# Down projection in a quantised gated FFN: high-part matmuls first, separate waits for the high and low parts

## The chip, the core and the metric

The kernel runs on one core of a Trainium2 chip. The core has five engines that run their own instruction streams and meet only through semaphores: TensorE (matmuls, weight loads), VectorE, ScalarE, GpSimd and SyncE, beside 16 DMA engines. The metric is the device time of one execution in microseconds (us); the median of three runs is given, and one further execution was taken with the profiler.

## What is computed

One layer with cross-attention and a gated feed-forward part (FFN), on x of 8 x 256 rows and 256 columns. The FFN, to which the change belongs, quantises its activations and weights and dequantises them at once; shortened:

```python
def act_qdq(x):                       # 16-bit steps from the maximum over the whole tensor
    scale = jnp.maximum(jnp.max(jnp.abs(x)) / qmax, 1e-12)
    return jnp.clip(jnp.round(x / scale), -qmax - 1.0, qmax) * scale
...
x = act_qdq(x)
up = act_qdq(x @ lpbq_dequant(w_up).T)
gate = act_qdq(x @ lpbq_dequant(w_gate).T)
sig = fixed_qdq_u16(jax.nn.sigmoid(gate))
gate = act_qdq(gate * sig)
o = act_qdq(gate * up)
return o @ lpbq_dequant(w_down).T
...
x = x + jnp.tanh(g_xattn[0]) * _L0_xattn_ref(_layernorm(x, axis=-1), ctx_1024, ...)
x = x + jnp.tanh(g_ffn[0]) * _L0_ffn_ref(_layernorm(x, axis=-1), ...)
```

The width of x is 256, the inner width of the FFN is 768. Each `act_qdq` needs the maximum over all rows before a single value can be rounded, so the FFN is a chain of stages with a global maximum between them.

## The kernel before

The 2048 rows are columns of the FFN's tiles. The inner width is cut into six tiles of 128 (`FT` = 6, index `ft`), so |gate| and |up| are 128 x 6 x 2048. The last stages, which the change touches, are these.

**Rounding and product (profile from 213 to 237 us).** For each tile `ft` the rounded magnitude of the gated value (`hq_of[ft]`, 16-bit integers, scaled by `FH`) and of the up value (`uq_abs`) are multiplied by VectorE (L1300), which keeps each tile's maximum in `row_max` and counts `o_done`. ScalarE makes the six `uq_abs` (`up_abs`, L593) and the rounded tiles 1 to 4 (`silu_abs`, L597, counted in `hq_done`); its order is written out by hand: up 0 to 3, silu 1, 2, up 4, silu 3, up 5, silu 4. VectorE rounds tiles 0 and 5 itself (`silu_int`, L1288); tile 5 reuses the buffer of tile 0, so it is rounded after the first product is done, ahead of the product of tile 3. After the sixth product the maximum goes over the partitions through TensorE (`maxima_to_all(4)`), and the scale `FO` of the product follows.

**Down projection (237 us to the end).** The 2048 rows are cut into eight chunks of 256 (`c` = 0 to 7, `OC`), each of two halves of 128 (`tt`). The product is rounded with `FO` to 16 bits (`oq`, ScalarE L612), given its sign (VectorE: `sign_bits`, `sign`, `signed`), and split into two fp16 parts, since fp16 can't hold 16 bits: the high part `o16[0]` is a copy of the signed value to fp16, the low part `o16[1]` is what remains (`low_product`, L1340). For chunk 0 VectorE makes both parts in halves (L1366, L1368; counted in `oh_first`, `ol_first`), for chunks 1 and 2 in whole chunks (L1374, L1340), and from chunk 3 (`FIRST_C`) the high part is ScalarE's (`product_high`, L618); `oh_done` and `ol_done` count the chunks. The weights have a high and a low part too (`wdT[0]`, `wdT[1]`). TensorE adds three products for each of the six tiles, high by high, high by low and low by high (`PASSES`): 18 matmuls of 128 x 256 for a half, 36 for a chunk, all through the helper `passes` (L653). Before each chunk it waits until the chunk's low part is done. The four result buffers `y_ps` are reused from chunk 4 on, after VectorE has scaled what is in them (`scale_down`, L1347, `ys_done`). In VectorE's loop over chunks 3 to 7 the order is: sign chunk c, sign bits of chunk c + 1, scale down chunk c - 3, low part of chunk c. GpSimd adds the scaled chunks 0 to 5 to the output in memory by DMA; the last two are added on chip (L1355, L1357) and stored by SyncE, half by half scaled.

**TensorE's warming matmuls.** Between the stages TensorE issues matmuls with no use (`keep_busy`, L648) while it waits: 52 (`BUSY_PRODUCT`), then nine (`BUSY_TILE`) after the fourth and nine after the fifth product, and 20 (`BUSY_DOWN`) between the transpose of the last maximum and chunk 0.

Of the kernel before, what the change touches and what calls it, by code (L numbers as in the profile page):

```python
# [17 lines left out]
P = 128  # L18
# [3 lines left out]
FT = F // P  # L22
NT = B * TT
N = B * S
# [3 lines left out]
HALF = N // 2  # L28
LAST_C = B - 2
FIRST_C = 3  # L30
OC = TT * P
# [4 lines left out]
TINY = 1e-12  # L36
SIG_STEPS = 65536.0
WARM_START, WARM_CONTEXT, WARM_FIRST, WARM_XQ, WARM_GATE = 30, 6, 6, 35, 16
BUSY_UP, BUSY_GATED, BUSY_PRODUCT, BUSY_TILE, BUSY_DOWN = 10, 8, 52, 9, 20
SIGN_BIT, ONE16 = -0x8000, 0x3C00  # L40
MASKED = -1e30
MASK_FLOOR = -1e29
# [12 lines left out]
def build(nc, x, ctx_in, mask, g_attn, g_ffn, w_q, w_kv, w_o, w_gate, w_up, w_down, out):  # L55
    f32, f32r, f16, bf16 = mybir.dt.float32, mybir.dt.float32r, mybir.dt.float16, mybir.dt.bfloat16
    i16, u16, u8 = mybir.dt.int16, mybir.dt.uint16, mybir.dt.uint8
    ALU, ACT, AX = mybir.AluOpType, mybir.ActivationFunctionType, mybir.AxisListType
# [7 lines left out]
    with ExitStack() as keep:  # L66
        def sb(name, shape, dt, stack=keep):
            return stack.enter_context(nc.sbuf_tensor(name, shape, dt))

        def sem(name):  # L70
            return keep.enter_context(nc.semaphore(name))
# [12 lines left out]
        wdT = [sb(f"wdT{k}", [P, FT, D], f16) for k in range(2)]  # L84
# [31 lines left out]
        SX, IX, SXQ, SG, IG, SGS, SU, SH, IU, IH, UFAC, HFAC, FH, SHU, SHUQ, SO, IO, FO, SOT, TOP = (sc[:, k:k + 1] for k in range(20))  # L116
# [40 lines left out]
        g_sb = sb("g_sb", [P, FT, N], f32)  # L157
# [7 lines left out]
        o16 = [u_sb[:, k * (FT // 2):(k + 1) * (FT // 2), :].bitcast(f16).rearrange("p f n -> p (f n)")  # L165
               .rearrange("p (f n) -> p f n", f=FT) for k in range(2)]
# [9 lines left out]
        hq_of = hq_abs + spare + hq_abs[0:1]  # L176
# [5 lines left out]
        y_ps = [a[:, :, :].rearrange("p (t h) m -> p t (h m)", t=TT)[:, :, 0:D] for a in s_ps] + [a[:, :, 0:D] for a in pair]  # L182
# [22 lines left out]
        s = {n: sem(n) for n in names}  # L205
# [207 lines left out]
        def _(act):  # L413
# [162 lines left out]
            with act.Fori(0, FT // 2) as i:  # L576
                for k in range(2):
                    ft = 2 * i + k
# [11 lines left out]
            def up_abs(ft):  # L590
                if ft >= len(uq_abs):
                    act.wait_ge(s["o_done"], ft - len(uq_abs) + 1)
                act.activation(uq_abs[ft % len(uq_abs)], u_sb[:, ft, :], ACT.Abs, scale=f_up[:, ft:ft + 1]).then_inc(s["uq_abs_done"], 1)  # L593

            def silu_abs(ft):

                act.activation(hq_of[ft], g_sb[:, ft, :], ACT.Identity, scale=FH).then_inc(s["hq_done"], 1)  # L597

            act.wait_ge(s["u_scaled"], 1)
            for ft in range(4):  # L600
                up_abs(ft)
            act.wait_ge(s["h_scaled"], 1)
            silu_abs(1)
            silu_abs(2)
            up_abs(4)
            silu_abs(3)
            up_abs(5)
            silu_abs(4)

            def product_int(c, k):  # L610

                act.activation(oq[k], g_sb[:, :, bass.ds(c * OC, OC)], ACT.Identity, scale=FO).then_inc(s["oq_done"], 1)  # L612
# [24 lines left out]
        def _(pe):  # L637
# [9 lines left out]
                for _ in range(n):  # L647
                    pe.matmul(bank[4], ident16[:, :], wdT[0][:, 0:TT, :].rearrange("p f n -> p (f n)"), start=True, stop=True)  # L648

            def passes(dst, pairs, start=True):  # L650

                for n, (w, r) in enumerate(pairs):
                    mm = pe.matmul(dst, w, r, start=start and n == 0, stop=n == len(pairs) - 1)  # L653
                return mm

            PASSES = ((0, 0), (0, 1), (1, 0))

            def step(i, b, project, score, attend, between=None):
# [82 lines left out]
                if project:  # L741
                    at_least(pe, "ctxT_done", u + 1)
                    if isinstance(u, int):
                        pe.wait_ge(s["wk_lo"], 1)
                    for ot in range(CT):
                        mm = passes(slot[1][:, ot * M:(ot + 1) * M], [(wkv[e][:, ct, ot * P:(ot + 1) * P], ctxT[f][:, ct, :])
                                                                      for ct in range(CT) for e, f in PASSES])
                    mm.then_inc(s["k_ready"], 1)
                    at_least(pe, "lnT_done", u + 1)
                    if isinstance(u, int):  # L750
                        pe.wait_ge(s["wq_lo"], 1)
                    for ot in range(CT):
                        mm = passes(q_ps[:, ot * S:(ot + 1) * S], [(wq[e][:, ct, ot * P:(ot + 1) * P], lnT[f][:, ct, :])
                                                                   for ct in range(CT) for e, f in PASSES])
                    mm.then_inc(s["q_ready"], 1)
                if between:
                    between()
                if attend:
                    at_least(pe, "outT_done", u - 1)
                    if not project:  # L760
                        at_least(pe, "x1_done", u - 1)
                    for tt in range(TT):
                        mm = passes(slot[0][:, tt * D:(tt + 1) * D], [(outT[e][:, ct, tt * P:(tt + 1) * P], wo[f][:, ct, :])
                                                                      for ct in range(CT) for e, f in PASSES])
                    mm.then_inc(s["y_ready"], 1)
# [175 lines left out]

            def down(c):
                if c:
                    pe.wait_ge(s["ol_done"], c + 1)
                if c >= 4:
                    pe.wait_ge(s["ys_done"], c - 3)
                for tt in range(TT):
                    if c == 0:
                        pe.wait_ge(s["ol_first"], tt + 1)
                    cols = slice(c * OC + tt * P, c * OC + (tt + 1) * P)  # L950
                    passes(y_ps[c % 4][:, tt, :], [(o16[a][:, ft, cols], wdT[e][:, ft, :])
                                                   for ft in range(FT) for a, e in PASSES]).then_inc(s["down_ready"], 1)

            for c in range(B):
                down(c)
# [3 lines left out]
        def _(dve):  # L959
            steps = [0]  # L960

            def then(ins):

                steps[0] += 1
                ins.then_inc(s["dve_step"], 1)
                dve.wait_ge(s["dve_step"], steps[0])
# [317 lines left out]
            then(dve.tensor_tensor(FH, SGS, IH, ALU.mult))  # L1284
            dve.sem_inc(s["h_scaled"], 1)

            def silu_int(ft):
                then(dve.tensor_scalar(hq_of[ft], g_sb[:, ft, :], FH, None, ALU.mult))  # L1288

            silu_int(0)  # L1290
            then(dve.tensor_tensor(SHU, SH, SU, ALU.mult))
            dve.tensor_scalar(SHUQ, SHU, 1.0 / ACT_MAX, None, ALU.mult)
            for ft in range(FT):
                if ft == 3:
                    dve.wait_ge(s["o_done"], 1)
                    silu_int(5)
                if 0 < ft < FT - 1:
                    dve.wait_ge(s["hq_done"], ft)
                dve.wait_ge(s["uq_abs_done"], ft + 1)
                dve.tensor_tensor_reduce(g_sb[:, ft, :], hq_of[ft], uq_abs[ft % len(uq_abs)], 1.0, 0.0, ALU.mult, ALU.max, row_max[:, ft:ft + 1]) \  # L1300
                    .then_inc(s["o_done"], 1)
# [133 lines left out]
```

## Time and profile before

| | |
|---|---|
| median of three runs | 280.98 us (280.54 to 281.22) |
| profiled execution | 282.36 us |
| its span, first to last instruction | 280.5 us |
| TensorE matmuls, weight loads busy | 90%, 64% |
| VectorE busy | 81% |
| ScalarE busy | 68% |
| GpSimd busy | 41% |
| mean granted TensorE clock | 0.976 |

Busy shares are means over stages that are limited by different engines: a busy share of TensorE also holds the warming matmuls. The chain of work that ended last is the view to begin with; the stages are then read in the timeline, one engine at a time, where a row gives its start, its length, and in brackets the idle time of the engine before it and who ended it. Matmul rows overlap a little, as their ends include the drain. The granted clock is 1.00 at 2.4 GHz and 0.50 at 1.2 GHz.

### The profile page before, as it was taken

The numbers are of one execution on the slowest core, as the hardware profiler recorded it, in microseconds if no ns is written. First come the engines' busy times: TensorE is split into PE (matmuls) and PEld (weight loads), VectorE is DVE, ScalarE is ACT, GpSimd is POOL, SyncE is SP. The second block draws the span as 40 slices with busy tenths as digits, with TensorE's granted clock in tenths as the row PEclk, the third lists the DMA queues.
The fourth block names the chain that finished last, engine by engine and source line by source line (L and its number), as shares of the span: only waits on it lengthen the run. The fifth ranks groups of instructions, "written<-read, shape, count | busy, mean of one in ns | idle before, by whom it ended". The sixth has DMA issues, their size and how long they took to land.

```text
span 280.5 us, 5071 instructions
## 1 busy us (share of the span) xinstructions
PE 252.8 (90%) x1874; PEld 178.3 (64%) x1874; DVE 226.6 (81%) x394; ACT 190.2 (68%) x340; POOL 113.7 (41%) x101
## 2 busy tenths in 40 slices
PE   5896999999999999986999999998985888979995
PEld 5875797969797979575755554443432333658884
DVE  3779798799896776787768554599999899999983
ACT  3455765867989967576256646999999991545730
POOL 4546061617779996102120740699602200001230
PEclk9798999999999999998899999999999999979999
DMA  6894101010100000000500000000000991001675
GB/s 235 247 358 174 41 0 40 0 37 0 37 1 1 1 0 0 0 2 20 207 2 0 0 0 0 4 0 1 0 0 7 200 209 35 0 0 11 76 100 118
DMA packets 10146, 15.18 MB, mean 54 GB/s; under 512 B 912, under 2 KB 6032, under 8 KB 10128
## 3 DMA queue, kind: packets, MB, share of 16 engines
q0 software_dynamic: 1728, 4.72, 10.2%
q1 hardware_dynamic: 7856, 9.44, 10.0%
q10 hardware_dynamic: 544, 0.79, 0.8%
q8 instruction: 10, 0.16, 0.2%
q14 instruction: 8, 0.07, 0.1%
HBM read 8.13 MB, written 3.67 MB: 42 GB/s over the span
## 4 chain that ended last, share of the span: by engine, by line
PE 52%; DVE 20%; ACT 18%; issue 6%; DMA 2%; POOL 1%; ACTq 0%; DVEq 0%
PE pair L653 21%; PE s_ps L653 14%; PE pair L671 4%; ACT xqT L593 4%; PE s_ps L707 3%; PE pair L738 3%; ACT u_sb L582 2%; ACT w_in L597 2%; ACT prob L464 2%; DVE smax L1043 2%; PE pair L643 2%; DMA wkv_sb<-in_L_xattn_Wkv 2%; DVE g_sb L1300 2%; PE s_ps L702 1%; PE pair L725 1%
## 5 line engine op out<-in xcount | busy, mean ns | idle before, releaser
L653 PE MATMUL s_ps<-xqT,w_in 128*128 128x512 f16 (+1 forms) x240 | 54.2, 379 | 1.5 <-ACT u_sb L582 1.4
L653 PEld LDWEIGHTS s_ps<-xqT,w_in 128*128 128x128 f16 (+1 forms) x240 | 22.9, 98 | 29.3 <-issue 3.4
L464 ACT ACTIVATE prob<-s_ps,neg_max 128x256 f32<-128x256 f32 x64 | 29.7, 489 | 5.9 <-DVE neg_max L1047 5.9
L307 POOL TENSOR_TENSOR prob<-prob,inv_sum 128x1024 f32<-128x1024 f32 x14 | 26.5, 1896 | 16.7 <-DVE inv_sum L1052 16.7
L648 PE MATMUL pair<-wdT,ident 128*128 128x512 f16 x116 | 26.2, 379 | 4.1 <-DVE row_max L1300 2.4
L371 POOL TENSOR_SCALAR gq<-g_sb,f_gate,ones 128x1024 int16<-128x1024 f32 x12 | 23.1, 1942 | 13.0 <-DVE f_gate L1243 13.0
L393 POOL DMA_DIRECT2D out_x<-w_in x6 | 5.2, 873 | 49.0 <-DVE w_in L1347 49.0
L648 PEld LDWEIGHTS pair<-wdT,ident 128*128 128x128 f16 x116 | 11.3, 99 | 17.8 <-DVE row_max L1300 3.4
L327 POOL TENSOR_TENSOR w_nat<-w_nat,blk 128x1536 f32<-128x1536 f32 x6 | 16.7, 2792 | 8.7 <-DVE xq L1212 8.5
L1043 DVE TENSOR_REDUCE smax<-s_ps 128x4 f32<-128x1024 f32 x16 | 19.5, 1220 | 0.6 <-PE s_ps L707 0.4
L653 PE MATMUL s_ps<-wdT,u_sb 128*128 128x256 f16 x144 | 17.9, 289 | 2.0 <-DVE u_sb L1340 2.0
L314 POOL TENSOR_TENSOR rstd<-var_eps,minus_half 128x2 f32<-128x2 f32 x8 | 5.6, 697 | 32.0 <-DVE var_eps L1005 32.0
L653 PEld LDWEIGHTS s_ps<-wdT,u_sb 128*128 128x128 f16 x144 | 14.7, 103 | 5.1 <-DVE u_sb L1340 2.3
L555 ACT ACTIVATE g_sb<-s_ps 128x512 f32<-128x512 f32 x16 | 9.5, 597 | 11.1 <-PE s_ps L653 10.9
L1221 DVE TENSOR_REDUCE chunk_max<-g_sb (+1 forms) x3 | 10.1, 3353 | 8.4 <-ACT g_sb L555 8.4
L707 PEld LDWEIGHTS s_ps<-kT,qT 64*128 64x128 f32 x192 | 12.4, 186 | 6.8 <-issue 6.8
L653 PE MATMUL pair<-wdT,u_sb 128*128 128x256 f16 x144 | 16.2, 273 | 0.1
L1266 DVE CUSTOM_DVE_ANT_0 g_sb<-uq 128x2048 f32<-128x2048 int16 x6 | 15.9, 2642 | 0.5 <-ACT uq L588 0.3
L653 PE MATMUL pair<-wkv,ctxT 128*128 128x256 f32 x96 | 13.6, 294 | 2.7 <-DVE kT L1038 2.7
L671 PE MATMUL pair<-ident,prob 128*128 128x128 f32 x112 | 15.7, 286 | 0.3 <-ACT probT L448 0.3
L707 PE MATMUL s_ps<-kT,qT 64*128 64x256 f32 x192 | 15.7, 296 | 0.0
L1261 DVE TENSOR_REDUCE row_max<-u_sb 128x1 f32<-128x2048 f32 x6 | 13.7, 2280 | 2.3 <-ACT u_sb L582 2.2
(183 smaller groups left out, 627.1 us busy)
## 6 DMA issues: line engine op xcount, KB each, us to landing
uq<-u_sb POOLq DMA_DIRECT2D x6, 512.0 KB, 9.3
ctx_sb<-in_ctx SPq DMA_DIRECT2D x8, 256.0 KB, 4.0
out_x<-x_all SPq DMA_DIRECT2D x8, 256.0 KB, 3.2
out_x<-w_in POOLq DMA_DIRECT2D x6, 256.0 KB, 4.1
x_all<-in_x SPq DMA_DIRECT2D x1, 1024.0 KB, 10.7
w_nat<-in_L_ffn_w_gate SPq DMA_DIRECT2D x1, 768.0 KB, 12.4
w_nat<-in_L_ffn_w_up SPq DMA_DIRECT2D x1, 768.0 KB, 14.5
w_nat<-in_L_ffn_w_down SPq DMA_DIRECT2D x1, 768.0 KB, 12.7
```

Source lines behind the costliest of these rows:

```text
L307: pool.tensor_tensor(prob[:, qt, :, :], prob[:, qt, :, :], inv_sum[:, qt * H:(qt + 1) * H].unsqueeze(2).to_broadcast([P, H, M]), ALU.mult) \
L327: return pool.tensor_tensor(w if out is None else blocks(out, m).rearrange("p (n k) -> p n k", k=BLOCK), w, number, ALU.mult)
L371: pool.tensor_scalar(gq[:, ft, cols], g_sb[:, ft, cols], f_gate[:, ft:ft + 1], ones[:, 0:1], ALU.mult, ALU.mult) \
L464: last = act.activation(prob[:, qt, h, :], s_ps[qt][:, h, :], ACT.Exp, bias=neg_max[:, qt, h:h + 1], scale=SCALE, accum_out=psum_row[:, k: ...
L593: act.activation(uq_abs[ft % len(uq_abs)], u_sb[:, ft, :], ACT.Abs, scale=f_up[:, ft:ft + 1]).then_inc(s["uq_abs_done"], 1)
L648: pe.matmul(bank[4], ident16[:, :], wdT[0][:, 0:TT, :].rearrange("p f n -> p (f n)"), start=True, stop=True)
L653: mm = pe.matmul(dst, w, r, start=start and n == 0, stop=n == len(pairs) - 1)
L671: mm = pe.transpose(pt_ps[h % 2][:, kt * S + qt * P:kt * S + (qt + 1) * P], prob[:, qt, place(h), kt * P:(kt + 1) * P], ident[:, :])
L707: mm = pe.matmul(s_ps[qt][:, place(h), :], qT[e][a:a + HD, hp, qt * P:(qt + 1) * P], kT[f][a:a + HD, hp, :], start=False, stop=n == len(PA ...
L1043: dve.tensor_reduce(smax[:, qt, 0:2, 0:2], s_ps[qt][:, :, :].rearrange("p (a b) m -> p a b m", a=2), AX.X, ALU.max) \
L1261: return dve.tensor_reduce(row_max[:, ft:ft + 1], u_sb[:, ft, :], AX.X, ALU.max, apply_absolute_value=True)
L1266: dve.tensor_tensor_reduce(g_sb[:, ft, :], gq_abs[ft % 2], rq[ft % 2], 1.0, 0.0, ALU.mult, ALU.max, top_in[:, 1, ft:ft + 1]) \
```

## The change

Three things are changed. In `down`, TensorE waits for the high part alone, does the 12 matmuls of a half that read it (with both weight parts), and waits for the low part (once a chunk, before the first half's low matmuls; in chunk 0 once a half) before the six matmuls that read that; the sum is the same, in another order, and `passes` can leave the accumulation open. The warming matmuls before chunk 0 become 12 instead of 20. And the rounding of tile 5 is cut in two: VectorE rounds columns 0 to 1023 at its old place, ScalarE the other 1024 behind `silu_abs(4)`; VectorE now waits for `hq_done` ahead of the last product as well.

```diff
-BUSY_UP, BUSY_GATED, BUSY_PRODUCT, BUSY_TILE, BUSY_DOWN = 10, 8, 52, 9, 20
+BUSY_UP, BUSY_GATED, BUSY_PRODUCT, BUSY_TILE, BUSY_DOWN = 10, 8, 52, 9, 12
...
-            def silu_abs(ft):
+            def silu_abs(ft, cols=slice(0, N)):
-                act.activation(hq_of[ft], g_sb[:, ft, :], ACT.Identity, scale=FH).then_inc(s["hq_done"], 1)
+                act.activation(hq_of[ft][:, cols], g_sb[:, ft, cols], ACT.Identity, scale=FH).then_inc(s["hq_done"], 1)
...
             silu_abs(4)
+            act.wait_ge(s["o_done"], 1)
+            silu_abs(FT - 1, slice(HALF, N))
...
-            def passes(dst, pairs, start=True):
+            def passes(dst, pairs, start=True, stop=True):
                 for n, (w, r) in enumerate(pairs):
-                    mm = pe.matmul(dst, w, r, start=start and n == 0, stop=n == len(pairs) - 1)
+                    mm = pe.matmul(dst, w, r, start=start and n == 0, stop=stop and n == len(pairs) - 1)
...
             def down(c):
                 if c:
-                    pe.wait_ge(s["ol_done"], c + 1)
+                    pe.wait_ge(s["oh_done"], c + 1)
                 if c >= 4:
                     pe.wait_ge(s["ys_done"], c - 3)
                 for tt in range(TT):
                     if c == 0:
+                        pe.wait_ge(s["oh_first"], tt + 1)
+                    cols = slice(c * OC + tt * P, c * OC + (tt + 1) * P)
+                    passes(y_ps[c % 4][:, tt, :], [(o16[0][:, ft, cols], wdT[e][:, ft, :]) for ft in range(FT) for e in range(2)], stop=False)
+                    if c == 0:
                         pe.wait_ge(s["ol_first"], tt + 1)
-                    cols = slice(c * OC + tt * P, c * OC + (tt + 1) * P)
-                    passes(y_ps[c % 4][:, tt, :], [(o16[a][:, ft, cols], wdT[e][:, ft, :])
-                                                   for ft in range(FT) for a, e in PASSES]).then_inc(s["down_ready"], 1)
+                    elif tt == 0:
+                        pe.wait_ge(s["ol_done"], c + 1)
+                    passes(y_ps[c % 4][:, tt, :], [(o16[1][:, ft, cols], wdT[0][:, ft, :]) for ft in range(FT)], start=False) \
+                        .then_inc(s["down_ready"], 1)
...
-            def silu_int(ft):
-                then(dve.tensor_scalar(hq_of[ft], g_sb[:, ft, :], FH, None, ALU.mult))
+            def silu_int(ft, cols=slice(0, N)):
+                then(dve.tensor_scalar(hq_of[ft][:, cols], g_sb[:, ft, cols], FH, None, ALU.mult))
...
                 if ft == 3:
                     dve.wait_ge(s["o_done"], 1)
-                    silu_int(5)
-                if 0 < ft < FT - 1:
+                    silu_int(FT - 1, slice(0, HALF))
+                if ft:
                     dve.wait_ge(s["hq_done"], ft)
```

## Rows read from the trace of the kernel before

**Rows 1.** Page, part 4: the chain that ended last, by engine and line.

```profile
PE 52%; DVE 20%; ACT 18%; issue 6%; DMA 2%; POOL 1%; ACTq 0%; DVEq 0%
PE pair L653 21%; PE s_ps L653 14%; PE pair L671 4%; ACT xqT L593 4%; PE s_ps L707 3%; PE pair L738 3%; ACT u_sb L582 2%; ACT w_in L597 2%; ACT prob L464 2%; DVE smax L1043 2%; PE pair L643 2%; DMA wkv_sb<-in_L_xattn_Wkv 2%; DVE g_sb L1300 2%; PE s_ps L702 1%; PE pair L725 1%
```

**Rows 2.** That chain in order of time, 244 to 281: start us, us, what.

```profile
256.36 0.96 DVE u_sb L1340
257.31 0.05 issue
257.36 4.11 PE pair L653 x36
261.46 7.86 PE s_ps L653 x72
269.32 7.87 PE pair L653 x72
```

**Rows 3.** Timeline of TensorE's matmuls: start us, us, line, operation, count, [idle before, releaser].

```profile
231.87 2.12 PE L648 MATMUL pair<-wdT,ident 128*128 128x512 f16 x9 [1.78 <-DVE row_max L1300]
...
237.17 4.48 PE L648 MATMUL pair<-wdT,ident 128*128 128x512 f16 x20
241.49 4.09 PE L653 MATMUL s_ps<-wdT,u_sb 128*128 128x256 f16 x36
247.60 5.77 PE L653 MATMUL s_ps<-wdT,u_sb 128*128 128x256 f16 x36 [2.02 <-DVE u_sb L1340]
```

**Rows 4.** Timeline of TensorE's weight loads, chunks 1 to 3.

```profile
247.59 5.49 PEld L653 LDWEIGHTS s_ps<-wdT,u_sb 128*128 128x128 f16 x36 [2.29 <-DVE u_sb L1340]
253.10 3.92 PEld L653 LDWEIGHTS pair<-wdT,u_sb 128*128 128x128 f16 x36
257.36 3.83 PEld L653 LDWEIGHTS pair<-wdT,u_sb 128*128 128x128 f16 x36 [0.34 <-DVE u_sb L1340]
```

**Rows 5.** Windows, TensorE: stretch, us, busy (count), granted clock, DMA share, GB/s.

```profile
245.75:247.50 1.75, 0.00 (x0) 1.00 0.00 0
248.00:251.00 3.00, 3.00 (x16) 0.50 0.00 0
...
232.00:234.00 2.00, 1.99 (x9) 1.00 0.26 49
```

**Rows 6.** Rounding stage: timeline of VectorE and ScalarE; one group of 1024-column roundings.

```profile
228.19 1.28 DVE L1288 TENSOR_SCALAR hq_abs<-g_sb,sc 128x2048 int16<-128x2048 f32 x1
230.23 1.99 ACT L597 ACTIVATE w_in<-g_sb,sc 128x2048 int16<-128x2048 f32 x1
232.25 2.29 DVE L1300 CUSTOM_DVE_ANT_0 g_sb<-w_in,xqT 128x2048 f32<-128x2048 int16 x1 [0.44 <-ACT w_in L597]
236.80 0.16 DVE L1186 TENSOR_REDUCE red_in<-row_max 128x1 f32<-128x6 f32 x1
...
L1256 DVE TENSOR_SCALAR uq<-uq 128x1024 uint16<-128x1024 f32 x3 | 2.1, 688 | 0.0
```

**Rows 7.** Timeline of VectorE: high parts of chunks 0 to 2, low part of 4.

```profile
242.43 0.36 DVE L1366 CAST u_sb<-xqT 128x768 f16<-128x768 int16 x1
245.99 0.56 DVE L1374 CAST u_sb<-xqT 128x1536 f16<-128x1536 int16 x1
250.10 0.56 DVE L1374 CAST u_sb<-xqT 128x1536 f16<-128x1536 int16 x1
260.15 0.95 DVE L1340 TENSOR_TENSOR u_sb<-xqT,u_sb 128x1536 f16<-128x1536 int16 x1
```

**Rows 8.** Timeline of ScalarE: high parts of chunks 3 and 7.

```profile
254.47 1.48 ACT L618 ACTIVATE u_sb<-xqT 128x1536 f16<-128x1536 int16 x1 [2.79 <-DVE xqT L1334]
...
269.65 1.48 ACT L618 ACTIVATE u_sb<-xqT 128x1536 f16<-128x1536 int16 x1 [2.31 <-DVE xqT L1334]
```

**Rows 9.** Windows, VectorE: stretch, us, busy (count), TensorE clock, DMA share, GB/s.

```profile
276.00:277.25 1.25, 0.24 (x2) 1.00 0.80 251
277.50:278.75 1.25, 0.57 (x2) 1.00 0.00 0
```

## The prediction

> **What bounds the kernel now.** I read the chain that ended last first [rows 1]: TensorE holds half of it, and line 653 (`passes`, which holds projections, gate, up and down) about a third. Followed in order of time [rows 2], its end is a run of TensorE: from 257.36 us five chunks of the down projection (36 + 72 + 72 matmuls) stand back to back to 277.19, at 7.86 / 72 = 0.109 us each, then VectorE scales the last tile and the last store closes the span at 280.5. What started that run is the row ahead of it: VectorE's low part of chunk 3 (`low_product`, L1340), from 256.36 to 257.31. So what the run's start is worth is what the time is worth; the matmuls behind it are fixed in number and have no gaps.
>
> TensorE's own rows [rows 3, 4] show how it came there. Chunk 0 ends at 245.58 (241.49 + 4.09). Then TensorE idles 2.02 us for the low part of chunk 1, starts its loads at 247.59, and needs 5.5 us instead of 3.9 for the 36 loads. The clock rows [rows 5] say why: still 1.00 in the idle time, then 0.50 (1.2 instead of 2.4 GHz) from 248 to 251. Chunks 1 and 2 take 257.02 - 247.59 = 9.43 us of weight loads together [rows 4], and TensorE reaches chunk 3 only 0.34 us ahead of its low part. The fall of the clock is therefore hidden today: without it TensorE would stand at chunk 3 and wait for VectorE all the same.
>
> In the rounding stage before (228 to 237 us) the order is ScalarE first: its last rounding (L597, from 230.23) ends at about 232.2, and VectorE, which had finished tile 3, idles 0.44 us for it before the product of tile 4 [rows 6].
>
> **The change, part by part: the high part first.** A chunk now starts when its high part is there, and its 12 high matmuls of the first half run while the low part is made.
> Chunk 1: its high part is VectorE's copy L1374, 245.99 + 0.56 = 246.55 [rows 7]. With the 0.05 us that lies between a releaser and the first load today (257.31 to 257.36, rows 2), loads start at 246.60, 0.99 us earlier than 247.59. The 12 high loads last to 247.9; the low part, whose end releases today's load at 247.59, is there by then. No stall.
> Chunks 1 and 2, with the clock falling as now: 246.60 + 9.43 = 256.03.
> Chunk 3: the high part is ScalarE's L618, 254.47 + 1.48 = 255.95 [rows 8], so TensorE goes straight on at 256.03, 1.33 us ahead of today. Its 12 high matmuls last 12 x 0.109 = 1.31, to 257.34; the low part is still VectorE's at 257.31, with the 0.05 us 257.36. The stall is 0.02 us, or, where the first low weights can't be loaded ahead of a wait that is still open, a spacing of 0.11 more. So chunk 3 ends 1.20 to 1.31 us earlier.
> If the clock does not fall: chunk 1 from 246.60 to 250.53, chunk 2 from 250.70 (high part 250.10 + 0.56 = 250.66, rows 7) to 254.63, chunk 3 at 256.00 for want of the high part, low matmuls at 257.36 instead of 257.31. That is 1.31 us earlier: the same. VectorE and ScalarE set chunk 3 in both branches.
> Chunks 4 to 7: TensorE is the slower one from here (3.93 us a chunk; VectorE's L1340 rows of chunks 3 and 4 stand 3.79 apart, rows 2 and 7). Chunk 4 would start at 260.0 and need its low part at 261.3; it is there at 260.15 + 0.95 = 261.10. By chunk 7 TensorE starts at 271.8, with the high part at 269.65 + 1.48 = 271.13 [rows 8]. The cover at chunk 4 is 0.2 us, growing by 0.13 a chunk; if it were gone, each tenth of a microsecond lost there would come off the gain once.
> I take 1.25 us: between the two ends, as the stall at chunk 3 is nearly nothing by the rows and only the weight load is unknown.
>
> What the new waits hold up: behind the wait for the low part are TensorE's six low matmuls, the second half of the chunk and the next chunk; only VectorE's `scale_down` waits for those, three chunks later in its own order, so VectorE's chain that makes the parts is not held.
>
> **Twelve instead of 20 warming matmuls before chunk 0.** Today's 20 end at 241.49, the moment chunk 0 starts. Twelve at 4.48 / 20 = 0.22 us each end at about 239.9 [rows 3]. The second half's high part comes at 242.43 + 0.36 = 242.79 [rows 7]; twelve high and six low matmuls from there end chunk 0 at 244.75. It isn't needed before 246.60, so this part is worth nothing by itself. Its cover is 1.85 us; it leaves TensorE idle for 1.85 us instead of 2.02, with a short gap before each half of chunk 0, so the clock may fall here as it does now, which both branches above hold.
>
> **The last tile's rounding.** VectorE rounds 1024 instead of 2048 columns: a row of that size takes 0.69 instead of 1.28 us [rows 6], so tile 3's product ends 0.6 us earlier. But tile 4's product waits for ScalarE's rounding until 232.25 either way: the idle time grows from 0.44 to about 1.0 us. ScalarE's added half comes behind it, about half of 1.99: done near 233.2, and even a whole tile would be done at 234.2, ahead of tile 5's product, which can't start before 232.25 + 2.29 = 234.54. Its wait for the first product is met before ScalarE comes to it: VectorE's rounding at 228.19 stands behind the same wait. VectorE's added wait holds the last product and the maximum (L1186, at 236.80) behind it, and is met too. Worth: 0.00. It moves one block of nine warming matmuls 0.6 us forward, so the idle time ahead of them shrinks from 1.78 to about 1.15 and that behind them grows as much; the clock was 1.00 behind the present gap [rows 3, 5].
> By the Trainium skill, "ScalarE: Activation LUTs" (Rules for kernel authors), a plain multiplication belongs on VectorE, and the rows agree that ScalarE is the slower one: 1.99 against 1.28 us for a tile [rows 6]. By that rule alone the half that moves would cost 1.0 and save 0.6, and the sum would be 0.4 us worse; it is not taken, as ScalarE's microsecond has free time beside it.
>
> **The tail.** The last store has no traffic in front of it: the DMA engines are at 0.80 until about 277.25 and at 0.00 from 277.5 to 278.75 [rows 9]. Moved forward by 1.25 us the store's packets start at about 277.5 or later, just behind the store before. The cover is small, a few tenths.
>
> **Sum.** Profiled execution: 282.36 us, of which the span is 280.5. High part first -1.25, warming 0, rounding 0, tail 0: span 279.3, execution 281.1. The median of the runs is 280.98, 1.38 below the profiled one; the same gain gives 279.7.
>
> **Rivals.**
> Every wait costs. TensorE now passes a wait in the middle of each chunk. If the first weights behind each cost a spacing even when the wait was met long before, chunks 3 to 7 lose 5 x 0.11 = 0.55 and the gain is 0.7: 280.3. Against: a chunk today starts with one or two waits, and the 72-matmul rows of two chunks each have no gap at the boundary inside [rows 2].
> By the Trainium skill, "TensorE: Matmul & The Clock Gate" (Step-by-step: what each phase is for), weight loads are pulled ahead of matmuls in flight. By that rule waits met early stay free and only chunk 3's open one costs a load, as in the sum.
> The clock falls late: slower. If chunks 1 and 2 run at full clock, TensorE idles from 254.63 to 256.00 before chunk 3. Should the clock fall behind that gap, chunks 3 and 4 run at half rate for as long as today's fall lasted, which cost 9.43 - 72 x 0.109 = 1.57 us, now with nothing to hide it: 1.57 - 1.25 = 0.3 slower, 281.3. It decides from the point where that gap is long enough. For it: the fall at 248 after 2.02 us idle. Against: 1.37 us is shorter, and 1.78 us before 231.87 left the clock at 1.00 [rows 3, 5].
> The split pays: if ScalarE were ahead of VectorE, the 0.59 would come on top: 279.1. Against: the 0.44 us for which VectorE waits.
> The change doesn't do what it says: if something other than the low part of chunk 3 released the run (the tail's store behind its neighbour, or the parts made later as engines meet), nothing is gained: 281.0.
>
> **How the numbers follow.** Forecast (279.4 to 280.1: the bounds 1.20 and 1.31, and 0.3 either side for the spread of the runs, 280.54 to 281.22) 0.70; every wait costs 0.11; late fall 0.07; no gain 0.08; the split pays 0.04. About 0.3%, 0.84 us here, is what a measurement can tell from no change: faster is below 280.14, slower above 281.82. Of the forecast 0.64 lie below the first, with the split 0.68. Of the late fall I give 0.04 to a fall of twice the length (2 x 1.57 - 1.25 = 1.9 slower, 282.9), which is slower; the rest, 0.28, is the same. The range 279.1 to 280.8 holds the forecast, the split and the costly waits and leaves out the late fall and the case without gain.
>
> **What would show it.** Right: first load of chunk 1 right behind L1374, near 246.6; first load of chunk 3 near 256.0, its low matmuls right behind L1340; last matmul near 275.9; span near 279.3; VectorE idle about 1.0 us before tile 4's product, with the time of the maximum behind it unchanged. Wrong: gaps of TensorE inside chunks 4 to 7; a clock of 0.50 after 256 us; a start of the last store that does not move with the last matmul; a maximum (L1186) at another time than 236.80.

## The result, and the profile after

| | kernel before | changed kernel |
|---|---|---|
| first comparison, median of 18 runs each | 281.10 us (280.14 to 282.58) | 279.27 us (278.16 to 280.64) |
| ratio, 95% interval | | 0.9926 [0.9904, 0.9949] |
| changed kernel again, median of 12 runs, beside 23 of the kernel before | 281.85 us (279.65 to 282.54) | 279.67 us (278.18 to 281.13) |
| ratio, 95% interval | | 0.9944 [0.9917, 0.9971] |
| profiled execution, its span | 282.36, 280.5 us | 278.16, 276.4 us |
| mean granted clock of that execution | 0.976 | 0.998 |

The kernel is faster, by 0.74% in the first comparison; the interval excludes no change. Put on the 280.98 us of the prediction, that ratio is 278.9 us, below the low end of the stated range (279.1); the forecast was a gain of 1.25 us, the comparison gives 2.1 by this ratio (1.8 by the medians). The two profiled executions even lie 4.2 us apart. Most of that is not the change, and the profile says where it is.

Changed kernel, timeline of VectorE (start us, us, line, operation): three of the reductions of a maximum, those over the normalised rows, over the gated values and over the last product (L1193, L1186 before).

```profile
129.43 0.16 DVE L1193 TENSOR_REDUCE red_in<-x_max 128x1 f32<-128x8 f32 x1
...
215.46 0.16 DVE L1193 TENSOR_REDUCE red_in<-top_in 128x1 f32<-128x6 f32 x1
...
233.94 0.16 DVE L1193 TENSOR_REDUCE red_in<-row_max 128x1 f32<-128x6 f32 x1
```

Kernel before, the same view, the first two of them (the third is in [rows 6]).

```profile
132.02 0.16 DVE L1186 TENSOR_REDUCE red_in<-x_max 128x1 f32<-128x8 f32 x1
...
218.32 0.16 DVE L1186 TENSOR_REDUCE red_in<-top_in 128x1 f32<-128x6 f32 x1
```

The changed kernel was 2.59 us ahead at the first of them, before any line that the change touches, and 2.86 at the second and at the third. From the second to the third, which holds the rounding stage, both take 18.48 us. What differs ahead of them is the clock. The largest part comes first: in the kernel before, TensorE runs at half clock (0.50) from 9 to 12 us, in the changed kernel at 1.00. Timeline of TensorE's matmuls, before:

```profile
9.65 2.86 PE L653 MATMUL pair<-ctxT,wkv 128*128 128x256 f32 x12
...
16.00 0.98 PE L707 MATMUL s_ps<-kT,qT 64*128 64x256 f32 x12
```

After:

```profile
9.05 1.68 PE L655 MATMUL pair<-ctxT,wkv 128*128 128x256 f32 x12
...
14.39 0.97 PE L709 MATMUL s_ps<-kT,qT 64*128 64x256 f32 x12
```

By the second of these rows the changed kernel is 1.61 us ahead. Then, in the kernel before, TensorE idles 2.73 us for VectorE's kT and runs at half clock behind that; in the changed kernel the same idle time is there and the clock holds, which makes the 1.61 us the 2.59. The windows, TensorE: stretch, us, busy (count), granted clock, DMA share, GB/s. Before:

```profile
22.00:25.00 3.00, 0.59 (x5) 1.00 0.77 279
26.00:29.25 3.25, 3.25 (x18) 0.50 0.00 0
129.00:132.00 3.00, 0.89 (x12) 0.97 0.00 0
132.00:135.00 3.00, 2.77 (x25) 0.50 0.73 266
```

After:

```profile
20.00:23.00 3.00, 0.98 (x9) 1.00 1.04 362
24.00:27.25 3.25, 2.88 (x25) 1.00 0.27 88
127.00:129.50 2.50, 0.49 (x6) 1.00 0.00 0
129.75:133.00 3.25, 2.28 (x38) 1.00 0.84 312
```

So whether the clock falls behind an idle stretch differs from execution to execution of the same code. The part that belongs to the change stands behind the third maximum. Changed kernel, timeline of TensorE's weight loads (start us, us, line, operation, count, [idle before, releaser]):

```profile
237.48 1.86 PEld L655 LDWEIGHTS s_ps<-wdT,u_sb 128*128 128x128 f16 x18 [0.91 <-DVE u_sb L1373]
239.99 1.86 PEld L655 LDWEIGHTS s_ps<-wdT,u_sb 128*128 128x128 f16 x18 [0.65 <-DVE u_sb L1373]
243.74 3.83 PEld L655 LDWEIGHTS s_ps<-wdT,u_sb 128*128 128x128 f16 x36 [1.89 <-DVE u_sb L1381]
247.86 3.83 PEld L655 LDWEIGHTS pair<-wdT,u_sb 128*128 128x128 f16 x36 [0.29 <-DVE u_sb L1381]
253.15 3.87 PEld L655 LDWEIGHTS pair<-wdT,u_sb 128*128 128x128 f16 x36 [1.46 <-ACT u_sb L620]
257.03 7.85 PEld L655 LDWEIGHTS s_ps<-wdT,u_sb 128*128 128x128 f16 x72
264.89 7.85 PEld L655 LDWEIGHTS pair<-wdT,u_sb 128*128 128x128 f16 x72
```

From the third maximum to the end of the last load it is 272.74 - 233.94 = 38.80 us; before it was 276.90 - 236.80 = 40.10 (the last row of the kernel before, behind those of [rows 4]):

```profile
269.05 7.85 PEld L653 LDWEIGHTS pair<-wdT,u_sb 128*128 128x128 f16 x72
```

That is the change: 1.30 us. The releasers have moved as the diff says: chunk 1 starts behind the copy L1381 (L1374 before) instead of the low part, chunk 3 behind ScalarE's high part (L620, L618 before). Moved by the 2.86 us, the first loads of chunks 1 and 3 stand at 246.60 and 256.01, where the prediction has them (246.6 and 256.0). Behind the last load both kernels need 3.6 us to the end of the span. The account of the two executions: 2.59 us ahead of the first maximum, 0.27 between the first and the second (the clock at 0.50 from 132 us), 1.30 in the down projection, together the 4.16 us by which the last load ends earlier (276.90 against 272.74).

The rounding stage of the changed kernel, and the rows that set chunk 3, from the timelines of VectorE and ScalarE:

```profile
225.33 0.75 DVE L1295 TENSOR_SCALAR hq_abs<-g_sb,sc 128x1024 int16<-128x1024 f32 x1
...
229.26 1.14 ACT L597 ACTIVATE hq_abs<-g_sb,sc 128x1024 int16<-128x1024 f32 x1
229.39 2.29 DVE L1307 CUSTOM_DVE_ANT_0 g_sb<-w_in,xqT 128x2048 f32<-128x2048 int16 x1 [0.97 <-ACT w_in L597]
...
251.61 1.48 ACT L620 ACTIVATE u_sb<-xqT 128x1536 f16<-128x1536 int16 x1 [2.79 <-DVE xqT L1341]
253.50 0.95 DVE L1347 TENSOR_TENSOR u_sb<-xqT,u_sb 128x1536 f16<-128x1536 int16 x1
```

Chunk 3's high part ends at 253.09 and its first load is at 253.15; its low part ends at 254.45, and the chunk's 36 loads take 3.87 instead of 3.83 us: the new wait in the middle costs 0.04. VectorE's half of the rounding takes 0.75 instead of 1.28 us, and it then idles 0.97 instead of 0.44 for ScalarE.

### The profile page after: what moved, and what is told of

Its sections match the earlier page's. It is cut to its first block, busy times and chain, and to the rows that moved or that the text cites. A ratio compares the mean times of both kernels' runs of the same rounds, so it can differ in the third digit from the quotient of the medians.

```text
span 276.4 us, 5057 instructions
## 1 busy us (share of the span) xinstructions
PE 245.9 (89%) x1866; PEld 172.0 (62%) x1866; DVE 225.8 (82%) x394; ACT 191.0 (69%) x341; POOL 113.7 (41%) x101
## 4 chain that ended last, share of the span: by engine, by line
PE 49%; DVE 20%; ACT 19%; issue 7%; DMA 2%; POOL 1%; ACTq 0%; DVEq 0%
PE pair L655 19%; PE s_ps L655 14%; ACT xqT L593 4%; PE pair L673 4%; PE s_ps L709 3%; PE pair L740 3%; ACT w_in L597 2%; ACT u_sb L582 2%; ACT prob L464 2%; DVE smax L1050 2%; DMA wkv_sb<-in_L_xattn_Wkv 2%; PE s_ps L704 1%; PE pair L890 1%; ACT uq L588 1%; PE pair L689 1%
## 5 line engine op out<-in xcount | busy, mean ns | idle before, releaser
L650 PE MATMUL pair<-wdT,ident 128*128 128x512 f16 x108 | 24.5, 379 | 4.1 <-DVE row_max L1307 2.4
L650 PEld LDWEIGHTS pair<-wdT,ident 128*128 128x128 f16 x108 | 10.5, 99 | 16.9 <-DVE row_max L1307 3.4
L655 PE MATMUL s_ps<-wdT,u_sb 128*128 128x256 f16 x144 | 16.4, 273 | 2.4 <-DVE u_sb L1381 1.6
L655 PEld LDWEIGHTS s_ps<-wdT,u_sb 128*128 128x128 f16 x144 | 13.9, 98 | 5.0 <-DVE u_sb L1381 1.9
L655 PEld LDWEIGHTS pair<-wdT,u_sb 128*128 128x128 f16 x144 | 13.8, 98 | 3.5 <-ACT u_sb L620 1.5
L673 PE MATMUL pair<-ident,prob 128*128 128x128 f32 x112 | 15.0, 277 | 0.7 <-POOL prob L307 0.4
## 6 DMA issues: line engine op xcount, KB each, us to landing
ctx_sb<-in_ctx SPq DMA_DIRECT2D x8, 256.0 KB, 3.9
out_x<-x_all SPq DMA_DIRECT2D x8, 256.0 KB, 3.0
out_x<-w_in POOLq DMA_DIRECT2D x6, 256.0 KB, 3.9
```

The lines of the kernel that those rows point to most:

```text
L655: mm = pe.matmul(dst, w, r, start=start and n == 0, stop=stop and n == len(pairs) - 1)
L673: mm = pe.transpose(pt_ps[h % 2][:, kt * S + qt * P:kt * S + (qt + 1) * P], prob[:, qt, place(h), kt * P:(kt + 1) * P], ident[:, :])
```

## The experiments

Theory A: starting with the high part is worth 1.3 us, and what the comparison shows beyond it is clock falls upstream that differ between executions. Theory B: the split of the rounding is worth something, as it shortens TensorE's idle time ahead of a warming block and spares a fall there. Theory C: the change itself spares more than 1.3 us behind the maximum in executions that the two profiles don't show. All measured times are beside runs of the kernel before on the same chip.

**High part first, without the split.**

```diff
-            act.wait_ge(s["o_done"], 1)
-            silu_abs(FT - 1, slice(HALF, N))
...
-                    silu_int(FT - 1, slice(0, HALF))
-                if ft:
+                    silu_int(FT - 1)
+                if 0 < ft < FT - 1:
```

> The change without its rounding split (VectorE rounds the whole last |h| tile again); the high-first order and the 12 warming matmuls stay. Theory A (the high-first order gives 1.3 us, the rest of the measured 1.8 to 2.1 us comes from clock falls far upstream that differ by chance): 1.3 us under the kernel before. Theory B (the split is worth something because it shortens TensorE's idle time ahead of the fifth product's warming block, and so spares a fall of the clock ahead of the last maximum in some executions): also 1.3 us, 0.5 to 0.8 us short of the whole change. Theory C (the high-first order is worth more, as it also shortens the idle time before chunk 3, behind which the clock falls in some executions of the kernel before): 1.8 to 2.1 us, as the whole change.

Measured: 279.86 us (12 runs), ratio 0.9968 [0.9940, 0.9996], 0.9 us under the kernel before. Theory C's 1.8 us lies outside the interval (0.1 to 1.7); theories A and B both say 1.3 here. In its profile the stage of the rounding takes 18.48 us and the maximum to the last load 38.80, both as in the whole change. Its three executions with a mean clock of 0.998 took 278.22 to 278.24 us; seven of the changed kernel with that clock took 278.16 to 278.39.

**The split alone.** The kernel before with the lines above the other way round.

> The kernel before with the rounding split alone (20 warming matmuls before chunk 0, chunks wait for the low part). Theories A and C: 0 us, within 0.2. Theory B: 0.5 to 0.8 us under the kernel before in the median; in the profile the last maximum (L1186) stands no later than 19.8 us behind the gate-product maximum's reduction of the stage before in either kernel where the clock holds.

Measured: 280.74 us, ratio 0.9999 [0.9978, 1.0019]. No gain is seen; the interval reaches to 0.6 us, so of theory B's 0.5 to 0.8 us it leaves out the upper part alone. In the profile the stage of the rounding takes 18.48 us with the split too.

**More warming ahead of the products, in the kernel before.**

```diff
-BUSY_UP, BUSY_GATED, BUSY_PRODUCT, BUSY_TILE, BUSY_DOWN = 10, 8, 52, 9, 20
+BUSY_UP, BUSY_GATED, BUSY_PRODUCT, BUSY_TILE, BUSY_DOWN = 10, 8, 58, 9, 20
```

> The kernel before with 58 instead of 52 warming matmuls ahead of the products: TensorE's idle time of 1.78 us before the block behind the fourth product shrinks to about 0.5 us, and nothing else changes. Theories A and C: 0 us. Theory B: the same 0.5 to 0.8 us as the split, since only the idle time matters and not who rounds.

Measured: 280.87 us, ratio 1.0006 [0.9984, 1.0029]: nothing, with theory B's 0.5 us just outside the interval. Its profile shows something else that was wanted, the kernel before with the clock up in the down projection. Timeline of the weight loads, chunks 1 to 3:

```profile
245.67 3.83 PEld L653 LDWEIGHTS s_ps<-wdT,u_sb 128*128 128x128 f16 x36 [2.29 <-DVE u_sb L1340]
249.79 3.83 PEld L653 LDWEIGHTS pair<-wdT,u_sb 128*128 128x128 f16 x36 [0.29 <-DVE u_sb L1340]
255.43 3.83 PEld L653 LDWEIGHTS pair<-wdT,u_sb 128*128 128x128 f16 x36 [1.82 <-DVE u_sb L1340]
```

Chunk 1 takes 3.83 instead of the 5.49 us of [rows 4], and TensorE then waits 1.82 instead of 0.34 us at chunk 3. From the maximum (234.88) to the end of the last load it is 40.10 us, as with the fall. The fall in the profile of the kernel before was hidden to the last tenth.

**Less warming ahead of the products, in the changed kernel** (`BUSY_PRODUCT` 49 instead of 52).

> The whole change with 49 instead of 52 warming matmuls ahead of the products: the idle time before the block behind the fourth product grows from 1.26 us back to about 1.9 us. Theories A and C: as the whole change, 1.8 to 2.1 us under the kernel before. Theory B: 0.5 to 0.8 us of it are lost, about 1.3 us under the kernel before.

Measured: 279.47 us, ratio 0.9965 [0.9944, 0.9985]; about 1.0 us under the kernel before (1.3 by the medians), nearer to theory B than to A. Its profile has the wider idle time (1.90 us) and no fall behind it, the stage still takes 18.48 us, and 38.79 follow. None of its twelve executions reached 278.2 us; five lie at 279.16 to 279.30. An upstream fall costs about that much too, so this experiment does not tell the two apart. Its profile also shows what the mean clock leaves out: the 12 matmuls that take 1.68 us from 9.05 in the changed kernel's profile (2.86 in that of the kernel before, at 0.50) take 2.46 here, and the first attention matmuls start 1.29 us later (15.68 against 14.39), though the granted clock reads 1.00.

**The upstream falls taken away.** In three places ahead of 130 us the idle time of TensorE is filled with warming matmuls, in the kernel before and in the changed one:

```diff
-WARM_START, WARM_CONTEXT, WARM_FIRST, WARM_XQ, WARM_GATE = 30, 6, 6, 35, 16
+WARM_START, WARM_CONTEXT, WARM_FIRST, WARM_XQ, WARM_GATE = 30, 14, 6, 35, 16
+WARM_VALUES, WARM_MAX = 36, 34
...
+                        if isinstance(u, int) and u == 1:
+                            pe.wait_ge(s["v_done"], 1)
+                            keep_warm(WARM_VALUES)
                         at_least(pe, "kT_done", u + 1)
...
+            keep_warm(WARM_MAX)
             maxima_to_all(0)
```

> The kernel before with three blocks of warming matmuls in TensorE's idle stretches ahead of the FFN (14 instead of 6 after the first context transposes, 36 ahead of the value projection of batch 1, 34 ahead of the maximum over the normalised rows), so that the clock does not fall there. Theory A (runs differ by clock falls ahead of 135 us, which the change does not touch): nearly all executions between 279.2 and 279.8 us, as those of the kernel before whose mean clock was 1.000 (279.4 to 279.6), and a spread under 0.6 us. If the spread of 2 us comes from elsewhere, it stays.

> The changed kernel with the same three blocks. Theory A (high part first gives 1.3 us, the rest of the measured difference was chance upstream): 277.9 to 278.4 us in nearly all executions, 1.25 to 1.35 us under the kernel before with the blocks. Theory C (the change spares 1.8 to 2.1 us by itself, as it also spares falls of the clock behind 230 us): 1.8 to 2.1 us under it. Under theory A this is also the fastest kernel of all, about 1 us under the changed one in the median.

| | runs | median us | range us |
|---|---|---|---|
| kernel before, beside them | 17 | 281.16 | 280.35 to 282.41 |
| kernel before with the blocks | 12 | 279.73 | 279.54 to 280.47 |
| changed kernel with the blocks | 6 | 278.63 | 278.30 to 279.06 |

The spread shrinks from 2.1 to 0.9 us and less, and the kernel before gains 1.4 us by blocks that the change has nothing to do with: the upstream falls make most of the spread, as theory A wants it. Theory A's ranges are not met in full: seven of the twelve executions of the kernel before lie below 279.8 us and the spread is not under 0.6, and of the changed kernel's six only one lies below 278.4. Why is open: the slowest execution with the blocks, 280.47, had a mean clock of 1.000, which does not count every slow stretch. The gap between the two kernels is 1.10 us here; with the next two kernels, which stand for the changed one as well, it is 1.32 (the 18 runs of the three have a median of 278.42). Theory C's 1.8 to 2.1 us is not there. In the profile of the changed kernel with the blocks the clock is at 0.50 from 209 to 212 us, which adds 0.05 us between the first two maxima (86.08 against 86.03). In that of the kernel before with the blocks the upstream clock holds and only chunk 1's fall is left, hidden as before. Timeline of its weight loads, chunks 1 to 3:

```profile
244.96 5.49 PEld L654 LDWEIGHTS s_ps<-wdT,u_sb 128*128 128x128 f16 x36 [2.29 <-DVE u_sb L1345]
250.47 3.92 PEld L654 LDWEIGHTS pair<-wdT,u_sb 128*128 128x128 f16 x36
254.73 3.83 PEld L654 LDWEIGHTS pair<-wdT,u_sb 128*128 128x128 f16 x36 [0.34 <-DVE u_sb L1345]
```

**Split and warming, now without the noise.** The changed kernel with the blocks, once without the rounding split, once with 20 instead of 12 warming matmuls before chunk 0.

> High part first with 12 warming matmuls, without the rounding split, with the three blocks. Theory A: as the whole change with the blocks, within 0.1 us; the split is worth nothing, as VectorE's fourth product waits for ScalarE either way. Theory B (the split spares a fall ahead of the last maximum): 0.3 us or more slower in the mean, with some executions 0.7 us or more slower than the rest.

> The changed kernel with the three blocks and 20 instead of 12 warming matmuls before chunk 0. Prediction's step (warming worth nothing, cover 1.85 us at chunk 0): chunk 0 ends about 0.7 us later than with 12 and still about a microsecond before the high part of chunk 1; time as with 12, within 0.1 us. Rival (the 20 hold up chunk 0 and with it chunk 1): 0.3 us or more slower.

Measured: 278.41 us (278.26 to 279.05) and 278.38 us (278.27 to 278.47), six runs each, against 278.63 with both. Neither the split nor the eight matmuls fewer show a gain; the differences of 0.2 us are not told from chance by these few runs. In the profiles 38.8 us follow the maximum in all three; with 20 matmuls chunk 0 ends later and TensorE's loads idle 1.31 instead of 1.89 us before chunk 1.

**The new order with the old waits.** The changed kernel with the blocks, but each chunk waits for its low part first:

```diff
-                    pe.wait_ge(s["oh_done"], c + 1)
+                    pe.wait_ge(s["ol_done"], c + 1)
...
-                        pe.wait_ge(s["oh_first"], tt + 1)
+                        pe.wait_ge(s["ol_first"], tt + 1)
...
-                    if c == 0:
-                        pe.wait_ge(s["ol_first"], tt + 1)
-                    elif tt == 0:
-                        pe.wait_ge(s["ol_done"], c + 1)
```

> The changed kernel with the three upstream blocks, its matmuls in the new order, but with the waits where they were: each chunk waits for its low part before the first high matmul. Theory A (the earlier start is the whole gain, the order by itself is worth nothing): as the kernel before with the blocks, 279.5 to 279.9 us, and 40.1 us from the maximum to the last weight load. Rival (the order of the matmuls or the shared weights of neighbouring matmuls make TensorE faster): under 279.2 us, with under 3.8 us of loads a chunk.

Measured: 279.64 us (279.53 to 280.23, 6 runs), as the kernel before with the blocks, and 40.1 us behind the maximum. The order of the matmuls is worth nothing, and neither are the split and the twelve warming matmuls, which this kernel has too; the earlier start is the whole gain.

**A fall of the clock at chunk 1 of the changed kernel.** None of the profiles of the changed kernel had one, so it was provoked by a shorter chunk 0, in two sizes:

```diff
-                    passes(y_ps[c % 4][:, tt, :], [(o16[1][:, ft, cols], wdT[0][:, ft, :]) for ft in range(FT)], start=False) \
+                    passes(y_ps[c % 4][:, tt, :], [(o16[1][:, ft, cols], wdT[0][:, ft, :]) for ft in range(FT if c else 1)], start=False) \
```

> The changed kernel with the three upstream blocks; in chunk 0 five of the six low matmuls of each half are left out (the first 256 rows of the output lack those products), so TensorE idles about 2.2 us instead of 1.6 before chunk 1 and the clock should fall there, as in the profile of the kernel before. The prediction's first branch: chunks 1 and 2 take about 9.4 instead of 7.9 us of loads, chunk 3 starts at most 0.1 us later than in the profile of the changed kernel, and from the maximum (L1193) to the last weight load it is 38.8 to 38.9 us as there. Rival (the fall is no longer hidden once chunk 1 starts earlier): 39.3 us or more.

Here TensorE idled 2.16 us and the clock held: 278.33 us (2 runs), 38.81 behind the maximum, so the branch was not seen. The second size leaves out the high matmuls of chunk 0 but one tile, too:

> As the kernel with the short chunk 0, but with three instead of 18 matmuls in each half of chunk 0 (the first 256 rows of the output lack the rest), so that TensorE idles about 3.4 us before chunk 1 and the clock should fall there. The prediction's first branch: chunk 3 starts within 0.1 us of where it starts with the clock up, and from the maximum to the last weight load it is 38.8 to 38.9 us. Rival (the fall is no longer hidden): 39.3 us or more.

Measured: 279.19 us (8 runs). In its profile the idle time was 2.87 us, from 240.96, and the clock fell within its first 0.8 us and stayed down until chunk 1 had run for 4.4 us. Windows, TensorE:

```profile
241.75:248.25 6.50, 4.41 (x21) 0.50 0.01 3
248.50:257.50 9.00, 9.00 (x84) 1.00 0.19 29
```

Timeline of its weight loads:

```profile
243.84 6.01 PEld L656 LDWEIGHTS s_ps<-wdT,u_sb 128*128 128x128 f16 x36 [3.06 <-DVE u_sb L1386]
249.86 7.85 PEld L656 LDWEIGHTS pair<-wdT,u_sb 128*128 128x128 f16 x72
```

Chunks 1 and 2 are one run with chunk 3, with no idle time left, and from the maximum (234.03) it is 39.40 us, 0.6 more than with the clock up: the rival's number. But this fall is longer than the one that the prediction had in mind. From the first load of chunk 1 to that of chunk 3 it is 9.94 us here (to the middle of the last row, 249.86 + 7.85 / 2), and 9.41 in the changed kernel with the clock up (243.74 to 253.15), as its loads idle 0.29 us before chunk 2 and 1.46 before chunk 3: chunk 3 starts 0.5 us later. With the fall of the kernel before the same two chunks take 9.43 us, 0.02 more than the 9.41. So by this estimate the branch holds as the prediction put it (no cost), and what a longer fall takes beyond 9.41 us is paid; a fall like that of the kernel before was not caught in the changed kernel.

**The changed kernel again.**

> The changed kernel once more, nothing edited. Theory A (the median of one set of runs moves with how many of its executions lose time to clock falls upstream): the median lies somewhere from 278.3 to 280.0 us and need not repeat 279.27; its executions with a mean clock of 0.998 or more lie at 278.1 to 278.5 us again, and against those of the kernel before with 1.000 (279.4 to 279.6) the gain is 1.25 to 1.35 us. Theory C (the change spares 1.8 to 2.1 us by itself): the median repeats 1.8 us under the kernel before or more.

Measured: 279.67 us, ratio 0.9944 [0.9917, 0.9971]: 1.6 us by that ratio, 2.2 by the medians (281.85 beside it). The median is where theory A puts it and as far under the kernel before as theory C says, so the medians don't decide. One of the twelve executions had a mean clock of 0.998 or more (278.18 us), against seven of 18 in the first comparison. Its profile has two upstream falls (behind 25 and 130 us), and 38.80 us behind the maximum.

The executions at the two ends of the mean clock, where it is on record, tell more. At the upper end the kernel before (six at 1.000, 279.40 to 279.90 us) and the changed one (eight at 0.998, 278.16 to 278.39) have medians 1.4 us apart; at the lower end (13 at 0.976, 282.10 to 282.46, and three at 0.980 or 0.981, 280.76 to 281.13) it is 1.3. Over all runs of the two kernels the means lie 1.7 us apart (30 runs at 279.47, 102 at 281.15), with a standard error of 0.2. Theory A's 1.3 and this 1.7 are two standard errors apart; whether upstream falls are a little rarer in the changed kernel, or these runs were lucky, is not settled.

## Why the prediction was right or wrong

- **What bounds the kernel: right.** The start of chunk 3 set the end, and the fall at chunks 1 and 2 was hidden: 40.10 us behind the maximum with the fall and without it.
- **High part first: right, at its upper end.** Chunk 1 starts 0.05 us behind L1381, chunk 3 0.06 behind ScalarE's high part. The full-clock branch said 1.31 us, 1.25 was taken, 1.30 was measured. The open cost, a weight load behind the wait in the middle, measured 0.04 us and not 0.11. Chunks 4 to 7 show no gap (72 loads in 7.85 us, as before), so waits met early cost nothing. The Trainium skill, "TensorE: Matmul & The Clock Gate" (Step-by-step: what each phase is for), says that weight loads are pulled ahead of matmuls in flight; these rows agree with it.
- **The fall branch: not caught, right by an estimate.** It was put at no cost. The fall of the kernel before makes chunks 1 and 2 9.43 us long, and chunk 3 starts 9.41 behind chunk 1 without it; the longer fall behind the shorter chunk 0 (9.94 us) cost 0.6.
- **Warming and rounding: right, 0.** VectorE's idle time grew to 0.97 us as forecast, and the stage kept its 18.48 us. By the Trainium skill, "ScalarE: Activation LUTs" (Rules for kernel authors), a multiplication belongs on VectorE; the rows agree that VectorE is the faster, 0.75 us for its half against 1.14 for ScalarE's. The 0.4 us that the prediction worked out by that rule did not appear: ScalarE's half ended at 230.40, before the product of tile 5 began at 231.61.
- **The tail: right.** 3.6 us behind the last load in both.
- **What failed: the step from the profile to the median, and with it the range.** "The same gain gives 279.7" was put with "0.3 either side for the spread of the runs, 280.54 to 281.22". Three runs gave that spread; 102 runs of the kernel before go from 279.40 to 282.58, and the interval of the first comparison is 0.6 us to either side with 18 runs of each kernel. The profile of before showed where most of the spread comes from, stretches at half clock far from the change (from 9, 26 and 132 us) and a mean clock of 0.976; the prediction read the clock only where the change is, and put what such stretches do to a median at nothing. So the mechanism was sized right (1.25 us forecast, 1.30 measured behind the maximum), and the spread was mis-sized.
- **What stays open.** The first comparison's 2.1 us has 0.8 more than the 1.30, and 1.30 us (a ratio of 0.9954) lies just outside its interval. None of it arises behind the second maximum in any profile: the rounding stage takes 18.48 us in both kernels, and what follows the third maximum repeats to 0.03 us in each. Four comparisons of kernels that start with the high part, without the blocks, gave 2.1, 0.9, 1.0 and 1.6 us by their ratios, so they scatter on both sides of 1.30 and a good part of the 0.8 can be luck; how much of it is, is not shown.
- **The rivals.** Costly waits, the split that pays, and a change without effect are refuted by the profiles. A late fall of the clock, between the start of chunk 3 and the last load, was in none of the profiles.

**A version that beats both.** The changed kernel with the three upstream blocks (with and without the split, with 12 and with 20 matmuls before chunk 0) ran at 278.38 to 278.63 us (ratios 0.9898 to 0.9910 against the kernel before, the three intervals together from 0.9866 to 0.9942), about 1 us under the changed kernel, which was measured in other comparisons (279.27 and 279.67 us). The blocks are worth as much as the change.

## What to carry to other kernels

Where an engine waits for two inputs that are finished one after the other, let it start on the first: the gain is the earlier start at the last place where it waits (here chunk 3), not the sum of all the earlier starts, and the order of the work by itself was worth nothing. Before a gain of half a per cent is forecast, look for everything else in the trace that can come or go between executions, above all stretches at half clock far from the change, and take the spread from there and not from three runs; then compare a stage from one fixed event to another (here the maximum to the last load), which repeated to 0.03 us while the whole time scattered by 2.5.

## What was not expected of the hardware

The granted clock does not answer an idle stretch of a given length in one way. Behind 1.13 us of idle time ahead of 8.49 us it fell in the profile of the kernel before and held behind 1.20 us at the same place in that of the changed one; behind 2.73 us ahead of 25 us it fell in the first and held in the second; behind about 2.0 us before chunk 1 it fell in the profile of the kernel before and held in that with 58 warming matmuls. Behind 2.16 us in the short chunk 0 it held; where chunk 0 had only six matmuls, it fell within 0.8 us of the idle time that followed. Nor does the mean clock count every slow stretch: in the profile with 49 warming matmuls the first 12 projection matmuls took 2.46 instead of 1.68 us at a reading of 1.00. The executions of one kernel form groups (the changed kernel's fastest at 278.16 to 278.39 us with a mean clock of 0.998, its slowest at 280.4 to 281.1), and warming matmuls in the idle stretches move most of them towards the fastest.
